# Two masked attentions: the product with the values in single slots, the way back one slot later

**Trace summary.** The page is one execution under the profiler, slowest core; times in us unless marked ns, Lnnn a source line. Parts: engine busy times, 40 slices in busy tenths (PEclk is TensorE's granted clock), DMA queues, the critical chain, the costliest instruction groups (busy, mean ns, idle before and its releaser), DMA issues. The chain is left out here.

```text
span 2129.7 us, 46901 instructions
## 1 busy us (share of the span) xinstructions
PE 1881.9 (88%) x14728; PEld 1560.9 (73%) x14728; DVE 1450.5 (68%) x3561; ACT 1178.4 (55%) x2600; POOL 628.2 (29%) x1131
## 2 busy tenths in 40 slices
PE   4999999999869999999996879989954897699968
PEld 3888998889748888989885757777734554566637
DVE  5667667766656776767666559879875673577735
ACT  2655556555435655556554258868843474247752
POOL 2444445434404544445433100000014033301131
PEclk8999999999989999999998979999976897779979
DMA  4100000000000000000001031121013531632210
GB/s 173 48 21 21 15 20 7 19 20 16 7 17 21 7 20 20 15 20 20 5 21 43 8 106 32 52 64 33 16 48 104 181 83 34 234 112 77 77 43 20
DMA packets 55345, 101.24 MB, mean 48 GB/s; under 512 B 7562, under 2 KB 31056, under 8 KB 54420
## 3 DMA queue, kind: packets, MB, share of 16 engines
q1 hardware_dynamic: 54180, 98.53, 14.3%
q10 hardware_dynamic: 1008, 0.70, 0.1%
HBM read 67.15 MB, written 26.54 MB: 44 GB/s over the span
## 5 line engine op out<-in xcount | busy, mean ns | idle before, releaser
L356 POOL TENSOR_TENSOR probs<-probs,denom 128x512 f32<-128x512 f32 x256 | 266.3, 1040 | 501.9 <-DVE denom L694 499.6
L683 DVE CUSTOM_DVE_ANT_0 junk<-bank,zeros,lk_pair 128x512 f32<-128x512 f32 x256 | 189.6, 746 | 41.0 <-PE bank L41 37.9
L1187 ACT ACTIVATE l1probs<-l1probs,l1neg_max 128x512 f32<-128x512 f32 x256 | 183.6, 721 | 49.9 <-DVE l1neg_max L1289 47.9
L571 ACT ACTIVATE probs<-bank,neg_max 128x512 f32<-128x512 f32 x256 | 175.9, 687 | 61.0 <-DVE neg_max L683 60.8
L1289 DVE CUSTOM_DVE_ANT_0 l1probs<-bank,l1mask 128x512 f32<-128x512 f32 x256 | 174.9, 686 | 30.9 <-PE bank L1083 26.2
L700 DVE TENSOR_TENSOR pt_lo<-bank,pt_hi 128x512 fp32r<-128x512 f32 x256 | 172.4, 673 | 6.5 <-ACT pt_hi L584 6.5
L584 ACT ACTIVATE pt_hi<-bank 128x512 fp32r<-128x512 f32 x256 | 152.4, 595 | 35.9 <-PE bank L466 35.9
L1094 PE MATMUL bank<-ident,l1probs 128*128 128x128 f32 x1024 | 159.4, 278 | 9.2 <-ACT l1probs L1187 6.0
L39 PE MATMUL bank<-pt_hi,v_hi 128*128 128x256 f32 x512 | 153.9, 301 | 7.9 <-DVE xs L670 5.7
L466 PE MATMUL bank<-ident,probs 128*128 128x128 f32 x1024 | 150.7, 272 | 1.1 <-POOL probs L356 1.1
L1094 PEld LDWEIGHTS bank<-ident,l1probs 128*128 128x128 f32 x1024 | 120.8, 142 | 41.3 <-issue 15.0
(11 more groups left out here) (402 smaller groups left out, 5671.7 us busy)
## 6 DMA issues: line engine op xcount, KB each, us to landing
raw<-in_packs_dram SPq DMA_DIRECT2D x17, 768.0 KB, 4.1
l3k_stack<-l_k_rows SPq DMA_DIRECT2D x32, 294.0 KB
l2k_stack<-l_k_rows SPq DMA_DIRECT2D x32, 196.0 KB
raw<-in_packs_dram SPq DMA_DIRECT2D x17, 277.0 KB, 2.7
wq_all<-in_wq_dram SPq DMA_DIRECT2D x2, 2048.0 KB, 8.2
l_k_rows<-l2k_hi SPq DMA_DIRECT2D x16, 256.0 KB, 3.1
l_k_rows<-l3k_hi SPq DMA_DIRECT2D x16, 256.0 KB, 3.0
l1q_stack<-l_q_rows SPq DMA_DIRECT2D x96, 32.0 KB
```

The source lines that it names most:

```text
L356: pool.tensor_tensor(probs[:, g % NPB, :], probs[:, g % NPB, :], denom[:, g % NPB:g % NPB + 1].broadcast_to([P, S]), ALU.mult)\
L571: act.activation(probs[:, g % NPB, :], s_bank(g), ACT.Exp, bias=neg_max[:, at], scale=SC0, accum_out=total[:, at]).then_inc(exp_ready, 1)
L683: dve.tensor_tensor_reduce(out=junk[:, g % 2, :], in0=s_bank(g), in1=zeros[:].broadcast_to([P, S]), scale=-SC0, scalar=lk_pair[:, b * QT + ...
L1187: act.activation(to, to, ACT.Exp, bias=at, scale=-1.0).then_inc(exp_ready, 1)
```

**Old kernel.**

| | before |
|---|---|
| median of three runs | 2133.72 us |
| lowest and highest | 2131.28 and 2137.64 us |
| the profiled execution, its own time | 2131.53 us |
| its span | 2129.7 us |
| TensorE matmul busy | 1881.9 us (88%) |
| VectorE busy | 1450.5 us (68%) |
| ScalarE busy | 1178.4 us (55%) |
| GpSimd busy | 628.2 us (29%) |

**Task.**

```python
# l2: scale = 16 ** -0.5, 512 keys; l3: divided by 16, 768 keys; 4 batches
scores = einsum('bhtd,bhsd->bhts', Q, K) * scale
scores = where(mask, scores, -inf)
attn = softmax(scores, axis=-1)
out = einsum('bhts,bhsd->bhtd', attn, V).reshape(B, T, 256) @ Wo
```

**Modification.** Each unit's two key tiles (0 and 1, 2 and 3, ...) are multiplied with the values in two consecutive slots instead of one. The copy of the product, its transposition, ScalarE's copy and the reciprocal stand one or two slots later, the turn moves from the last slot of a group to slot 3 of the next, and the output projection from slot 5 to slot 6. The order of the bank ring follows.

```diff
-        OUT_SLOT = 5
+        OUT_SLOT = 6
@@ the ring of banks, and the same lines in TensorE's list (back(G - 3), turn(...))
-                if s == 5 and 0 <= G - 3 < NG:
+                if s == 6 and 0 <= G - 3 < NG:
                     ring.append(("back", G - 3))
-                if s == NS - 1 and 0 <= G - 3 < NG and (G - 3) % 4 == 3:
-                    ring.append(("turn", (G - 3) // 4))
+                if s == 3 and 0 <= G - 4 < NG and (G - 4) % 4 == 3:
+                    ring.append(("turn", (G - 4) // 4))
@@
-        av_slots = {4 * u + 6: u for u in range(U)}
+        av_slots = {4 * u + 6 + k: 2 * u + k for u in range(U) for k in range(2)}
@@ tensor
                         if s + late * NS in av_slots and 0 <= G - 2 - late < NG:
-                            for k in range(2):
-                                av(G - 2 - late, 2 * av_slots[s + late * NS] + k)
+                            av(G - 2 - late, av_slots[s + late * NS])
@@ scalar: the copy behind back, and the copy behind turn
-                    if s == 6 and 0 <= G - 3 < NG:
+                    if s == 7 and 0 <= G - 3 < NG:
-                    if s == 0 and 0 <= G - 4 < NG and (G - 4) % 4 == 3:
+                    if s == 4 and 0 <= G - 4 < NG and (G - 4) % 4 == 3:
@@ vector: the copy of the product, and the reciprocal
-                    if s == 2 and 0 <= G - 3 < NG:
+                    if s == 3 and 0 <= G - 3 < NG:
-                    if s == 7 and 0 <= G - 3 < NG:
-                        done = G - 3
+                    if s == 1 and 0 <= G - 4 < NG:
+                        done = G - 4
```

More of the change, by code:

```diff
@@ L1773, in _ @@
                         if s + late * NS in av_slots and 0 <= G - 2 - late < NG:
-                            for k in range(2):
-                                av(G - 2 - late, 2 * av_slots[s + late * NS] + k)
+                            av(G - 2 - late, av_slots[s + late * NS])
                     if s == 2 and 0 <= G - 1 < NG:
                         shift_rows(G - 1)
-                    if s == 5 and 0 <= G - 3 < NG:
+                    if s == 6 and 0 <= G - 3 < NG:
                         back(G - 3)
-                    if s == NS - 1 and 0 <= G - 3 < NG and (G - 3) % 4 == 3:
-                        turn((G - 3) // 4)
+                    if s == 3 and 0 <= G - 4 < NG and (G - 4) % 4 == 3:
+                        turn((G - 4) // 4)
                     if s == OUT_SLOT and 0 <= G - 4 < NG and (G - 4) % 4 == 3:
@@ L1863, in _ @@
                            .then_inc(turn_copied, 1)
-                    if s == OUT_SLOT + 1 and 0 <= G - 4 < NG and (G - 4) % 4 == 3:
-                        b = (G - 4) // 4
+                    if s == (OUT_SLOT + 1) % NS and 0 <= G - 4 - (OUT_SLOT + 1) // NS < NG and (G - 4 - (OUT_SLOT + 1) // NS) % 4 == 3:
+                        b = (G - 4 - (OUT_SLOT + 1) // NS) // 4
                         act.wait_ge(out_done, b + 1)
```

**Forecast.** The prediction took both loops to run close to what TensorE needs. Its terms, -13 + 8.8 - 1.5 = -5.7 us, led from 2133.7 to 2128 us, range 2117 to 2138 us.

**Outcome.** New time over old: 1.0198, so slower.

| | before | changed |
|---|---|---|
| median | 2133.07 us (4 runs) | 2175.64 us (4 runs) |
| lowest and highest | 2131.28 and 2137.64 us | 2168.51 and 2184.53 us |
| ratio to before | | 1.0198, 95% interval 1.0146 to 1.025 |
| the profiled execution, its span | 2131.53, 2129.7 us | 2182.41, 2180.6 us |
| TensorE matmul busy | 1881.9 us (88%) | 1940.5 us (89%) |

What follows compares the result with a forecast made beforehand.

Steps and rivals of the forecast that it cites:

- 13 us of waiting come off.: Second and third attention loops: halved bursts shorten TensorE's waits for the exponentials, taking 13 of 34.3 us off the path.
- 80 hand-overs at 0.11 us, 8.8 us.: Both loops: 2 more hand-overs a group in the second attention, 3 in the third, together costing 8.8 us.
- The turn no longer waits, 3.3 us; I give back 1.8 us.: Turn: saves 3.3 us waiting for GpSimd; closer output projection and copies ahead of the shift take 1.8, leaving 1.5.
- The give-back: After the turn: projection three slots behind instead of six, GpSimd's copies ahead of the next shift; 1.8 us lost.
- the rival: Both loops: only 4 us of waits go, hand-overs cost 8.8, eight turns 10 against 3.3; over 0.3% slower given 0.19.

**Why the prediction was wrong.**

**The main cause.** TensorE's clock in the second attention. Splitting each product with the values over two slots leaves TensorE's clock at half speed once it has fallen: 124 us of the loop of the second attention ran at half clock (1.2 GHz) instead of 11 us, and the loop took 154.5 us instead of 112.5, which is 42.0 of the 50.9 us between the two profiled executions. With the products put back whole and all else of the change kept, the kernel took 2136.3 us, level with the 2135.0 us of before beside it; with the split alone, and the way back (copy, transposition and reciprocal of a finished group) where it had been, 2201.5 us. A group that takes 5.97 us at full clock takes 10.51 us at half, so each microsecond at half clock loses 0.43 us; the 113 us more are worth about 49 us if those of before lost as much. At full clock the new slots of this loop are 8 us faster, and the new pauses add 3, so 44 us by this estimate, against 42.0 measured in the loop.

**What sets it off.** The clock fell behind pauses of TensorE in which it waits for the shift (the negated row maxima, brought to the queries by DMA). The kernel before has one of 2.0 us ahead of the second attention's loop; it lost the clock there too, and regained it in about 7 us. The change kept that pause and added two of 1.6 us later in the loop, behind turns (the transposition of a finished batch). With whole products the clock came back after 3 to 17 us behind each pause for the shift in this loop; with the split it stayed down for 61, 31 and 31 us, each time until the output projection of a batch, inside which it rose. When GpSimd's additions in front of the shift were moved behind it and the starting pause was filled with extra products, the pauses went, the clock kept up from the first turn on, and the split kernel took 2135.8 us, level with before (ratio 0.9986, interval 0.9946 to 1.0027). The Trainium skill, in "TensorE: Matmul & The Clock Gate", section "HAM oscillation", tells of waits for transfers that lower the clock again and again. This trace agrees, with the fall at 1755.7 us behind the wait of 1.57 us that ended at 1754.6. Its section "What's actually happening" has activity of TensorE release the throttle. If the profile's busy time is taken for activity, this case does not bear that out: matmuls cover 50.00 of 50.00 us from 1690 to 1740 us, and the clock stays at 0.50.

**"13 us of waiting come off."** The prediction had the smaller bursts shorten TensorE's waits for the exponentials. Right as a mechanism. At full clock a plain group of the second attention fell from 6.45 to 5.97 us, although it has two more hand-overs (a product followed by other matmuls), so by the balance about 0.76 us of waiting a group did go; over 16 groups that is 12 us. In the third attention four groups took 1.7 us more: 12 hand-overs make 1.7 us, and TensorE had 1.5 us of waits that were not there before, 1.0 of them for the row maxima of VectorE. By the balance some 1.5 us of waiting came off there as well, and the new waits, which the sum had put at nothing, took them back.

**"80 hand-overs at 0.11 us, 8.8 us."** Near in size: two half bursts take 1.14 us where one whole took 1.00, so 0.14 us each and 11 us for 80. At full clock the second attention's loop comes to -8 us and the third's to +7 us: an even trade, not a gain of 5.7.

**"The turn no longer waits, 3.3 us; I give back 1.8 us."** In the second attention the turn waited 1.3 us once instead of 3.3 us in four waits. The give-back was mis-sized and put in the wrong place: the waits for the shift's transfer came to 5.1 us, 2.0 of which were there before, and GpSimd's two copies of the turned batch, which the prediction blamed, have no part in them, since with the shift's piece put ahead of them the waits were 5.1 us still. The new ones come from the reciprocal's move to slot 1 of the next group: behind it GpSimd divides, adds 2.7 us of a finished batch's output, and only then serves the shift; with the reciprocal left in its old slot only the starting pause was there. These microseconds were small; what they set off was not.

**The step that failed.** The forecast was 2128 us, from fewer waits against more hand-overs. The matmul durations in that sum were read at full clock, and the sum took for granted that the clock would stay there; it put the change of the time at half clock at nothing, where it came to 113 us of the second attention's loop, worth about 49 us. The clock stood nowhere in the rival either (TensorE's stream already the bound, and new waits at the turns), which at 2145 us stayed 31 us short. Two signs were in the profile before: the clock in the page's slices falls to 7 and 6 tenths in the last third of the span, to 7 in three slices that touch the two loops, and the third attention ran its first 31 us at half clock after its own pause, with whole products.

**What stays open.** Why the split holds the clock down. Whole products are no warrant: the third attention of the kernel before needed 31 us to come back. Its first spell at half clock lasted 31, 14 and 10 us in the three profiled executions with whole products and 34, 86, 85, 44 and 13 us in the five with the split, so the two ranges overlap there; in the second attention they do not, with at most 17 us against at least 31. Nor is a pause needed every time: in one execution with the starting pause filled the clock fell at the start, in another with the same instructions it did not. Nor is the length of the wait enough to tell: in the kernel before the clock fell for 4 us behind a wait of 0.66 us, and did not behind two others of 0.7. Runs of the split kernels spread over 16 to 52 us and those of the kernel before, beside them, over 22 and 34; the fastest run of the kernel with the widest spread had a mean clock of 0.925 and its slowest 0.896.

**What to carry to other kernels.**

Before a burst of matmuls is cut into smaller ones to smooth a pipeline, read the granted clock stretch by stretch: where the kernel already dips behind a pause, the pattern of the slots can decide how long the dip lasts, and that can outweigh every wait in the sum. A helper engine's long job that stands in front of a short one feeding TensorE is worth moving behind it: here it removed the pauses behind the turns. A rise in TensorE's busy time with an unchanged number of matmuls was here the sign of a lower clock, not of more work.

**What was not expected of the hardware.**

- TensorE at half clock with matmuls covering 50.00 of 50.00 us did not return to full clock for 61 us, and then did so inside 12 matmuls of 128x128 by 128x256 (from 0.41 to 0.28 us each). With bursts of 16 instead of 8 instructions of the products with the values it returned after 3 to 17 us in the same loop.
- With the same instructions at the start of the second attention, one execution kept the full clock for over 45 us and another was at 0.50 from 1686 us, 4 us behind the loop's start, with no wait of TensorE over 0.5 us in the 5 us ahead of the fall.
